# Storing and shifting the rows tile by tile, with two tiles' first copies issued from ScalarE, and the first two chunks multiplied in two column parts

**Profiler page.** How to read it: one execution, slowest core, us unless ns; L and a number is a source line. 1 busy time by engine, 2 the same in 40 slices (tenths; PEclk the granted TensorE clock), 3 DMA queues, 4 the chain that set the end, 5 groups by cost and what they waited for, 6 DMA issues and landing times.

```text
span 1594.0 us, 25749 instructions
## 1 busy us (share of the span) xinstructions
PE 1519.2 (95%) x10506; PEld 808.2 (51%) x10506; DVE 659.4 (41%) x1370; ACT 531.0 (33%) x910; POOL 725.9 (46%) x659
## 2 busy tenths in 40 slices
PE   6999999999999999999999999999999999989884
PEld 5554444545455454554454555555545555565641
DVE  4532113142412342511132336565463746555655
ACT  2332111131311111111142436364453645353644
POOL 2333224342343333324343447566575756564553
PEclk9999999999999999999999999999999999999986
DMA  9603205032030312307040101010111110000000
GB/s 255 185 17 108 60 14 146 15 93 65 33 105 13 113 28 68 81 30 200 1 110 1 18 1 32 17 48 16 42 24 41 33 40 16 16 22 16 15 14 34
DMA packets 107612, 87.09 MB, mean 55 GB/s; under 512 B 51152, under 2 KB 83520, under 8 KB 107495
## 3 DMA queue, kind: packets, MB, share of 16 engines
q1 hardware_dynamic: 100295, 82.47, 18.3%
q10 hardware_dynamic: 7200, 2.97, 0.7%
HBM read 57.08 MB, written 26.94 MB: 53 GB/s over the span
## 4 chain that ended last, share of the span: by engine, by line
PE 83%; DVE 6%; ACT 5%; POOL 2%; issue 1%; DMA 1%; SPq 1%; ACTq 0%; POOLq 0%; DVEq 0%
PE hidden_bank L1774 14%; PE outs_bank L1785 10%; PE outs_bank L1580 9%; PE outs_bank L1581 9%; PE outs_bank L1582 9%; PE hidden_bank L1580 7%; PE hidden_bank L1581 7%; PE hidden_bank L1582 7%; PE aux_bank L1615 4%; PE outs_bank L1870 2%; PE aux_bank L1580 1%; PE aux_bank L1582 1%; PE aux_bank L1581 1%; DVE abs_max L1410 1%; PE aux_bank L1574 1%
## 5 line engine op out<-in xcount | busy, mean ns | idle before, releaser
L1120 POOL TENSOR_TENSOR hidden_low<-hidden,hidden_high 128x512 f16<-128x512 f32 x128 | 154.1, 1204 | 485.5 <-DVE hidden_high L1553 485.5
L996 ACT ACTIVATE hidden<-hidden_bank,b 128x512 f32<-128x512 f32 x128 | 88.0, 688 | 592.7 <-PE hidden_bank L1582 592.6
L1553 DVE CAST hidden_high<-hidden 128x512 f16<-128x512 f32 x128 | 57.3, 448 | 338.2 <-ACT hidden L996 338.1
L1580 PE MATMUL hidden_bank<-condT_high,w_high 128*128 128x512 f16 x512 | 196.6, 384 | 0.6 <-POOL condT_low L1047 0.6
L1581 PE MATMUL hidden_bank<-condT_low,w_high 128*128 128x512 f16 x512 | 196.4, 384 | 0.0
L1582 PE MATMUL hidden_bank<-condT_high,w_low 128*128 128x512 f16 x512 | 196.1, 383 | 0.0
L1580 PE MATMUL outs_bank<-w_high,hidden_high 128*128 128x512 f16 x512 | 194.3, 380 | 0.0
L1581 PE MATMUL outs_bank<-w_low,hidden_high 128*128 128x512 f16 x512 | 194.1, 379 | 0.0
L1582 PE MATMUL outs_bank<-w_high,hidden_low 128*128 128x512 f16 x512 | 194.0, 379 | 0.0
L1084 POOL TENSOR_TENSOR hidden_low<-hidden,hidden_high 128x512 f16<-128x512 f32 (+3 forms) x99 | 104.2, 1053 | 180.9 <-ACT hidden_high L930 180.8
L1774 PE MATMUL hidden_bank<-condT_high,oct_gate 128*128 128x512 f16 (+3 forms) x396 | 137.8, 357 | 8.1 <-ACT b_rows L917 7.1
(11 more groups left out here) (293 smaller groups left out, 2742.3 us busy)
## 6 DMA issues: line engine op xcount, KB each, us to landing
x_between<-x SPq DMA_DIRECT2D x8, 1024.0 KB, 4.3
x<-x_between SPq DMA_DIRECT2D x8, 1024.0 KB, 5.2
out<-x SPq DMA_DIRECT2D x32, 256.0 KB, 2.0
x<-in_x SPq DMA_DIRECT2D x7, 1024.0 KB, 5.3
row_bias<-cond_bias SPq DMA_DIRECT2D x22, 256.0 KB, 3.9
stage<-in_L_ffn_inter_w SPq DMA_DIRECT2D x8, 512.0 KB, 6.5
stage<-in_L_ffn_output_w SPq DMA_DIRECT2D x8, 512.0 KB, 7.6
x_shifted<-x_padded_high SPq DMA_DIRECT2D x30, 130.0 KB, 2.6
```

The lines of the kernel that those rows point to most:

```text
L996: nc.scalar.activation(h32[:, f % 2, :], hid_bank[f % 2][:, :], ACT.Gelu_apprx_tanh, bias=h.b1[:, f:f + 1], scale=1.0 / WS).then_inc(s_act ...
L1120: nc.gpsimd.tensor_tensor(hid[1][:, f % 3, :], h32[:, f % 2, :], hid[0][:, f % 3, :], ALU.subtract).then_inc(s_hl0, 1)
L1580: nc.tensor.matmul(out_ap, left[0], right[0], start=start and k == 0, stop=False)
```

**Timings so far.**

| what | us |
| --- | --- |
| median of three runs | 1592.17 |
| the profiled execution | 1595.96 |
| its span in the profile | 1594.0 |
| TensorE busy | 1519.2 (95%) |
| TensorE busy, 60 to 200 us | 139.52 of 140 |
| TensorE busy, 200 to 825 us | 621.37 of 625 |
| TensorE busy, 825 to 1594 us | 712.47 of 769 |
| first matmul of the feed-forward step | 33.74 after the start of the span |

**Computes.**

```python
def _L0_cond_ref(x, c, weight, c_weight, bias):      # x 128x32x512, 9 taps, 4 channel groups
    out = lax.conv_general_dilated(x, weight, window_strides=(1,), padding=[(4, 4)], feature_group_count=4, ...)
    ctx = jnp.einsum('nd,od->no', c, c_weight)
    return out + ctx[:, :, None] + bias[None, :, None]

def _L0_ffn_ref(input, inter_w, inter_b, output_w, output_b):   # 512 -> 2048 -> 512
    h = jax.nn.gelu(jnp.einsum('bsd,df->bsf', input, inter_w) + inter_b, approximate=True)
    return jnp.einsum('bsf,fd->bsd', h, output_w) + output_b

x = x + _L0_ffn_ref(_L0_cond_ref(x, cond_128, ...), ...)
x = x + _L1_ffn_ref(_L1_cond_ref(x, ...), ...)       # and so on to L3
```

**Modification.**

- The rows of all groups are split by tile (chunks 3 to 6 of the group before, where chunk 3 held all four tiles), each tile's parts are stored to DRAM in their own transfers, and its shifted copies wait for that tile's stores alone.
- For the first group, the shifted copies of tiles 1 and 3 are issued from ScalarE's queue, ahead of its conditioning work; those of tiles 0 and 2 from SyncE's, where weight piece 0 now stands behind all of them.
- The first group's chunks 0 and 1 are multiplied in two column parts: 384 columns (tiles 0 to 2) when three tiles are split, 128 (tile 3) when the fourth is.
- The filler matmuls ahead of the convolutions go from 8 to 5, and the 8 behind them are gone.

```diff
-WARM_BEFORE, WARM_BEHIND = 8, 8
+WARM_BEFORE = 5
...
+        def shifted_copies(eng, m):
+            dst, done, _ = shifted_rows(m)
+            for s in range(2):
+                v = h.xpad[s].rearrange("(m j c) d -> m c j d", j=JB, c=C)[m]
+                for k in range(SHIFTS):
+                    at = (SHIFTS * s + k) * C
+                    eng.dma_start(dst[at:at + C, :, 0:XW - k], v[:, :, k:XW]).then_inc(done, 16)
...
             def shifted(n):
-                sp.wait_ge(s_xl, n - 1)
-                for s in range(2):
-                    sp.dma_start(rows(h.xpad[s], n), xs[s][:, :, :]).then_inc(s_xpad, 16)
-                sp.wait_ge(s_xpad, 32 * (n - 1))
-                for t in range(GT):
-                    shift_tile(n, t)
+                store(n, 0)
+                store(n, 1)
+                shift(n, 0)
+                store(n, 2)
+                shift(n, 1)
+                store(n, 3)
+                shift(n, 2)
+                shift(n, 3)
...
-            store_low(0)
-            store_low(1)
-            store_low(2)
+            for t in range(GT):
+                store_low(t)
             shift_first(0)
-            store_low(3)
-            shift_first(1)
+            shift_first(2)
             piece(0)
-            shift_first(2)
-            shift_first(3)
             piece(1)
...
             conv_high()                                  # ScalarE
+            for t in (1, 3):
+                act.wait_ge(s_xp0[t], 32)
+                shifted_copies(act, t)
             act.wait_ge(s_ctx, 1)
...
-                    if f == SPLIT_AT and n > 0:          # GpSimd and VectorE
-                        split(n + 1)
+                    if SPLIT_AT <= f < SPLIT_AT + GT and n > 0:
+                        split(n + 1, f - SPLIT_AT)
...
             cond(0, 3)                                   # TensorE
-            keep_busy(WARM_BEHIND)
+            def hidden0(n, f, cols):
+                return passes(hid_bank[f % 2][:, cols], [([w[:, kc, f * P:(f + 1) * P] for w in h.w1],
+                                                         [t[:, n % 2, kc, cols] for t in cT]) for kc in range(KD)])
+            pe.wait_ge(s_wl, 1)
+            for done, cols in ((GT - 1, slice(0, (GT - 1) * P)), (GT, slice((GT - 1) * P, GR))):
+                pe.wait_ge(s_cl, done)
+                for f in range(2):
+                    ins = hidden0(0, f, cols)
+                    if done == GT:
+                        ins.then_inc(s_hid0, 1)
...
                     if m > 1:
                         pe.wait_ge(s_act0, m - 1)
-                    if m < 2 * PIECES // 2:
-                        pe.wait_ge(s_wl, f // 2 * 2 + 1)
-                    passes(hid_bank[f % 2][:, :], ...).then_inc(s_hid0, 1)
+                        if m < 2 * PIECES // 2:
+                            pe.wait_ge(s_wl, f // 2 * 2 + 1)
+                        hidden0(n, f, slice(0, GR)).then_inc(s_hid0, 1)
```

More of the change, by code:

```diff
@@ L410, in layers @@
         s_xh0 = sem("s_xh0")
-        s_x1h, s_x1l = sem("s_x1h"), sem("s_x1l")
-        s_xp1 = [sem(f"s_xp1{t}") for t in range(GT)]
+        s_xp = [sem(f"s_xp{t}") for t in range(GT)]
         s_xp0 = [sem(f"s_xp0{t}") for t in range(GT)]
@@ L420, in layers @@
         s_mixld = [sem(f"s_mixld{p}") for p in range(2)]
-        s_xpad = sem("s_xpad")
         s_x3 = [sem(f"s_x3{p}") for p in range(2)]
@@ L493, in shifted_rows @@
             return x3[:, m % 2], s_x3[m % 2], 64 * (m // 2 + 1 if m < 2 else m // 2)
+        def shifted_copies(eng, m):
[5 more added lines that the diff above has]
+                    eng.dma_start(dst[at:at + C, :, 0:XW - k], v[:, :, k:XW]).then_inc(done, 16)
         def split_done(m):
-            return L0G + m - GT * L1G // 2 - GT if m >= GT * L0G + GT else L0G - 1
+            return m - GT + 1
         def conv_area(m):
@@ L562, in shift_tile, with store, shift @@
                     sp.wait_ge(s_cmm, m - 1 if m > GT + 1 else m - 3)
-                dst, done, _ = shifted_rows(m)
+                shifted_copies(sp, m)
+            def store(n, t):
+                sp.wait_ge(s_xl, GT * (n - 1) + t + 1)
                 for s in range(2):
[L565 to L568, removed]
+                    sp.dma_start(rows(h.xpad[s], n)[:, t, :], xs[s][:, t, :]).then_inc(s_xp[t], 16)
+            def shift(n, t):
+                sp.wait_ge(s_xp[t], 32 * n)
+                shift_tile(n, t)
             def shifted(n):
-                sp.wait_ge(s_xl, n - 1)
-                for s in range(2):
-                    sp.dma_start(rows(h.xpad[s], n), xs[s][:, :, :]).then_inc(s_xpad, 16)
-                sp.wait_ge(s_xpad, 32 * (n - 1))
-                for t in range(GT):
-                    shift_tile(n, t)
+                store(n, 0)
[6 more added lines that the diff above has]
+                shift(n, 3)
             first = rows(a["x"].rearrange("b c d -> (b c) d"), 0)
@@ L596, in shift_first @@
                 sp.wait_ge(s_xp0[t], 32)
-                shift_tile(0, t)
+                shifted_copies(sp, t)
             def store_low(t):
@@ L618, in _ @@
                 piece(p)
[L620 to L634, removed]
+            store(1, 0)
+            store(1, 1)
+            shift(1, 0)
+            store(1, 2)
+            shift(1, 1)
+            store(1, 3)
             for p in range(8, 14):
                 piece(p)
-            shift_second(2)
+            shift(1, 2)
             piece(14)
             piece(15)
-            shift_second(3)
+            shift(1, 3)
             sp.wait_ge(s_wl, PIECES)
@@ L1033, in _, with split @@
             nc.gpsimd.memset(h.sums[:, :], 0.0).then_inc(s_const, 1)
[L1035 to L1040, removed]
+            def split(n, t):
+                pool.wait_ge(s_xh, GT * (n - 1) + t + 1)
+                nc.gpsimd.tensor_tensor(xs[1][:, t, PAD:PAD + D], x_of(n)[:, t, :], xs[0][:, t, PAD:PAD + D],
+                                        ALU.subtract).then_inc(s_xl, 1)
             def x_of(n):
@@ L1145, in link, with split @@
                 dve.wait_ge(s_dve, steps[0])
-            def split(n):
+            def split(n, t):
                 if n < L0G:
@@ L1154, in split @@
                 wait(dve, s_cmm, 4 * n)
-                nc.vector.tensor_copy(xs[0][:, :, PAD:PAD + D], src[:, :, :]).then_inc(s_xh, 1)
+                nc.vector.tensor_copy(xs[0][:, t, PAD:PAD + D], src[:, t, :]).then_inc(s_xh, 1)
             def split_second(t):
[L1158 to L1161, removed]
+                split(1, t)
+                dve.wait_ge(s_xh, t + 1)
                 nc.vector.tensor_tensor(xs[1][:, t, PAD:PAD + D], xb[1][:, t, :], xs[0][:, t, PAD:PAD + D], ALU.subtract
-                                        ).then_inc(s_x1l, 1)
+                                        ).then_inc(s_xl, 1)
             def mixed(m, layer, w):
@@ L1555, in _ @@
                         split_second(f)
-                    if f == SPLIT_AT and n > 0:
-                        split(n + 1)
+                    if SPLIT_AT <= f < SPLIT_AT + GT and n > 0:
+                        split(n + 1, f - SPLIT_AT)
                     if f in COND_AT:
@@ L1726, in _ @@
             cond(0, 3)
-            keep_busy(WARM_BEHIND)
+            def hidden0(n, f, cols):
[8 more added lines that the diff above has]
+                        ins.then_inc(s_hid0, 1)
             for n in range(L0G):
-                conds = [[t[:, n % 2, kc, :] for t in cT] for kc in range(KD)]
                 pe.wait_ge(s_cl, 4 * n + 4)
@@ L1746, in _ @@
                         pe.wait_ge(s_act0, m - 1)
-                    if m < 2 * PIECES // 2:
-                        pe.wait_ge(s_wl, f // 2 * 2 + 1)
-                    passes(hid_bank[f % 2][:, :], [([w[:, kc, f * P:(f + 1) * P] for w in h.w1], conds[kc])
-                                                   for kc in range(KD)]).then_inc(s_hid0, 1)
+                        if m < 2 * PIECES // 2:
+                            pe.wait_ge(s_wl, f // 2 * 2 + 1)
+                        hidden0(n, f, slice(0, GR)).then_inc(s_hid0, 1)
                     if f > 1:
```

**Forecast.** The prediction took the chain ahead of the first chunk (issue, landing, convolutions) as the bound: 2.9 us from the convolutions plus 2.4 from column parts, 5.3, less a little for piece 0, 5; 1587 us, 8 in 10 within 1584 to 1590.5.

**Outcome.** The kernel needs nearly the same time, 0.17% less.

| | before | after |
| --- | --- | --- |
| median of 20 runs each, us | 1592.82 (1590.66 to 1596.35) | 1590.62 (1587.6 to 1592.95) |
| ratio, 95% interval | 1 | 0.9983 [0.9975, 0.999] |
| span of the profiled execution, us | 1594.0 | 1589.4 |
| group 1's first convolution starts at, us | 64.99 | 63.87 |
| group 7's second convolution starts at, us | 664.05 | 659.00 |

By the ratio the change is worth 2.7 us (0.0017 of 1592.82), with 1.6 to 4.0 us as its interval: faster, and about half of the 5 us forecast; the median lies 0.1 us above the upper end of the range, beside a median of before that is 0.65 us above the one that the forecast started from.

A forecast was written before the change was run, and what follows sets the result against it.

The forecast's parts named there:

- Two queues end the convolutions 2.9 us earlier: First group's opening: two issuing queues and piece 0 moved back end the convolutions at 27.5 us, 2.9 us earlier.
- The clock: First convolutions: without the pause before tile 2, the fall to 0.50 at 25 to 28 us may be spared, about 1.3 us.
- Column parts win 2.4 us: Chunks 0 and 1: three quarters, 3.9 us, can run while tile 3 is split; 2.4 us of it counted as won.
- The later groups are worth zero: From 200 to 825 us: splitting and storing later groups by tile moves work nobody waits for, priced at zero.
- The way to the other side: Opening: without filler the clock falls to 0.50, piece 0 arrives some 5 us late, ending near 1594 us; slower given 0.05.

The follow-up runs named there:

- the whole opening alone: Kernel before with copies on two queues, piece 0 behind them, fewer fillers, chunks 0 and 1 in column parts; later groups stored whole: ratio 0.9997, 0.5 us faster.

**Why the prediction was right in direction and wrong in size.**

The main cause, outright: the change is three parts, and two of them win what the third loses in part. Multiplying the first chunks in two column parts, with the fewer fillers, won (alone 3.0 us, 1.0 to 5.1). Splitting, storing and shifting the later rows by tile won less (alone 1.3 us, -0.3 to 3.0, and 1.9 us, 0.6 to 3.3, in two timings; 1.1 and 2.2 us between two pairs of kernels that differ by it alone), by taking away a wait of 2.2 us ahead of the last group's first convolution. Issuing half of the first shifted copies from a second queue lost: with them put back on one queue, the changed kernel was 4.1 us faster than before instead of 2.7, and its chunk 2 started at 36.22 instead of 37.81 us. Within each pair the intervals overlap; the signs agree in every pair.

That the total came out at half of the forecast is luck in part. All of the 5 us were put on the opening, and the whole opening alone gave 0.5 us (-0.8 to 1.9); the other 2.2 us came, by these times, with the later groups, which were priced at zero.

- **"Two queues end the convolutions 2.9 us earlier": the step that failed.** The prediction took issuing and landing as one chain and shortened it. The DMA engines were full all the while (share 1.03 to 1.13 from 12 to 23 us in the changed kernel), and with the second queue tile 1's copies moved beside tile 0's. Tile 0's last copy landed near 18.3 us instead of 15.9, its convolution started 2.4 us later, and the convolutions ended at 30.9 instead of 30.4 us. The Trainium skill says in "DMA: Bandwidth & Descriptors", section "Issuing engines are not separate DMA queues", that transfers started by different engines run on the same DMA engines and interleave, and that starting them on several engines saves only the sequencer's time to start them. The traces agree: the last copy was issued near 16 instead of 19 us, and the convolutions gained nothing from it. The prediction did name the full DMA engines, but used them only for the last copy, not for the first, which is the one that TensorE waited for. It also took tile 2's last landing, 23.0 us, for the last of the sixteen: that was tile 3's, near 27.0 us before and near 23.5 us after, where the forecast had 21.
- **The clock.** The prediction hoped to be spared the half clock at 25 to 28 us; it came at 20 to 23 us instead, behind the new idle time of 2.6 us. With that idle time filled, the clock held and tile 0's convolution took 2.49 instead of 3.80 us, yet the next group's first convolution came 1.5 us later, not earlier. With the whole opening alone, tile 0's convolution took 2.49 us behind an unfilled idle time of 2.15 us, and that gained nothing either. So the clock was not what was missing.
- **What was in the way instead** is a stop in the middle of tile 2's convolution, in which TensorE waits for nothing that the profile shows as a wait. In the three kernels with two queues it ended at 26.96, 26.99 and 27.20 us; in the kernel before at 25.03, and in one of two traces with the old opening at 25.68. In the three other traces the matmul in question ran at about 25.4 us and later without a stop. Its place is fixed in TensorE's stream: after 35 of 80 matmuls with 16 filler instructions ahead, after 41 with 10, after 29 with 22, always a sum of 51. A late load of instructions fits. The page lists a queue for them:

```profile
q8 instruction: 84, 1.38, 0.4%
```

  That is 84 packets of 16 KB for 10,506 matmuls and as many weight loads, 125 matmuls to a packet. In all eight traces one such packet starts between 22 and 25 us. Where there is a stop, it ends 2.5 to 2.9 us behind that start (packets at 22.10, 23.04, 24.34, 24.42 and 24.66 us for the stops that ended at 25.03, 25.68, 26.96, 26.99 and 27.20); where there is none (22.44, 22.46 and 23.58 us), TensorE reached the matmul about 3 us or more behind the start. 127 matmuls further on, seven of the eight traces have a second stop, of 0.2 to 2.3 us, that ends 2.3 to 2.6 us behind the next packet's start. The packet itself starts 5.7 to 6.5 us behind tile 0's convolution in seven traces (7.2 in the other), and with two queues that convolution starts at 18.4 to 18.5 us with or without fillers. So the late first landing may well have set the stop too, which would be why filling the idle time gained nothing; these are times that fit, and no run moved the packet alone.
- **"Column parts win 2.4 us": right in kind and near in size.** From the end of the convolutions to chunk 2 took 8.6 us before (30.36 to 38.93) and 7.0 after (30.85 to 37.81), 1.6 us less. Alone, with one queue and the fewer fillers, it took 6.25 us (30.24 to 36.49), 2.3 us less, and the next group's first convolution came 2.4 us forward.
- **"The later groups are worth zero": wrong, and the trace of before said so.** The prediction read 621 of 625 us busy and stopped there. The list of waits of the same stretch had 2.2 us on one shifted copy. From the last convolution of the group before to the last group's second, with the wait between, the traces take 70.6 us in the kernel before and 69.0 to 69.3 in two others that store the rows whole, but 66.8 in all that store them by tile. That is 2.2 to 3.8 us; the upper end is the kernel before, where the convolution behind the wait also took 3.96 us, while in the two others it took 2.49.
- **Why by tile times at less than that.** All five traces without the wait have a fall of the granted clock between 840 and 855 us, which costs 1.7 us in each, and end 929.4 to 930.4 us after group 7's second convolution. Two traces with the wait have no such fall and end 926.8 us after it; the kernel before has both the wait and the fall, and takes 929.95. So the fall is about half to two thirds of the difference of 2.6 to 3.6 us. The idle time ahead of it is the same in both kinds, a wait of 2.7 us on GpSimd. The changed kernel and then the opening alone, in windows:

```profile
840.00:845.00 5.00, 2.28 (x15) 1.10 (x13) 1.44 (x2) 1.56 (x3) 3.15 (x4) 1.00 0.00 0
845.00:850.00 5.00, 5.00 (x17) 1.91 (x16) 0.00 (x0) 0.00 (x0) 0.77 (x1) 0.66 0.00 0
```

```profile
845.00:850.00 5.00, 2.28 (x11) 0.90 (x10) 0.75 (x1) 0.68 (x2) 2.33 (x3) 1.00 0.00 0
850.00:855.00 5.00, 5.00 (x27) 2.53 (x25) 0.75 (x1) 1.11 (x2) 0.43 (x1) 1.00 0.00 0
```

  In both, TensorE idles 2.72 us of a window (5 less 2.28); behind it the clock is 0.66 in the one and 1.00 in the other. The timed executions point the same way: their mean granted clock is 0.9813 to 0.9819 in the five timings of kernels that store by tile, and 0.9821 to 0.9826 in those that store the rows whole, the kernel before among them. The 0.0006 between the means are about 1 us of 1590 (an estimate, if lost clock is lost time). That makes chance in these few traces less likely, but what would tie the clock to the storing stays open. It is a possible reason why a part that shows 2.2 us or more in the trace times at 1.3 and 1.9.
- **The way to the other side** that was named, half clock in the convolutions and piece 0 some 5 us late, came true in part: the half clock came, and ScalarE split the first weight piece at 24.3 instead of 20.6 us. Neither is shown to have cost anything: with the clock held the kernel came out no faster, and the piece's landing was on no chain that was followed.

**What to carry to other kernels.**

With the DMA engines full, a second issuing queue did not make the first transfer land earlier here, it brought it in 2.4 us later; keep what is needed first alone at the head, and check with one trace whether issue time or landing ends the wait. A stretch that is 99% busy can still hold a single wait that shows 2.2 to 3.8 us in the traces, beside a forecast of 5: read the list of waits of every stretch that a change touches before pricing it at zero. What is computed from parts that are ready, here 384 of 512 columns, can run while the last part is on its way, and that gain came near the size computed, 1.6 and 2.3 us against 2.4.

**What was not expected of the hardware.**

- A single execution's opening scatters: with the same order of transfers on one queue, TensorE had tile 2's last copy at 23.0, 23.9 and 26.1 us, with the DMA engines full.
- TensorE's stops on "issue" sit at a fixed count of instructions (51 fillers and matmuls of tile 2 together, then 127 matmuls on) and end 2.3 to 2.9 us behind the start of a 16 KB packet on the instruction queue: at 25.0 and 25.7 us in the openings with one queue that had one in tile 2's convolution, at 27.0 to 27.2 us with two.
- The same idle time of 2.7 us was followed by a fall of the granted clock in six of eight traces, at 1.7 us each, and by full clock in two. Likewise the wait of 2.0 to 2.3 us ahead of group 7 was followed by a clock of 0.60 in one trace and by full clock in two.
